# The second layer of an early-fusion model: row-wise work by blocks of 128 tokens, one unrolled program by images

### Which function is being tuned?

```
x  = layernorm(h2)                        # h2 = h1 + gate * y0[slot]
xr = x * rsqrt(mean(x * x) + 1e-6) * norm_scale
uvb = silu(xr @ W1 + b1)                  # 128 -> 640
u, v, base = split(uvb, [256, 256, 128])
q = base * gamma[0] + beta[0];  k = base * gamma[1] + beta[1]
s = rope(q @ k.T / 128)                   # rotary on the 142 x 142 scores
o = (u * (relu(s) ** 2 @ v)) @ W2 + b2
h3 = h2 + x + o
r3 = h3 + layernorm(h3);  xf = layernorm(layernorm(h3)) * gamma + beta
```

### What does the change do?

`layer1` is written anew. Row-wise work goes by blocks of 128 tokens of the 9,088 (71 blocks, in 18 groups of up to four), whatever image a token belongs to. Transposed tokens and the three projections that have tokens along the free axis (`xrT`, `bT`, `uT`) have a place in SBUF for all tokens, and the projections take 512 tokens at a time. Scores, v and the product with v stay by image. The loop and the two merged programs give way to one unrolled program with one image a step; work of a group is placed at a fixed distance in steps from the group's first or last image. Applying the per-row factors (`xr`, `hb`, `r3`, `xf`) and making q and k moves from VectorE to ScalarE, one activation with scale and bias each. GpSimd makes the factors for a group of four blocks at once. Slots and gates stay in SBUF from the routing phase, so the table in DRAM, its store and its load go away. The core of the diff:

```diff
-L1N = 4
+LEAD, HBR = 10, 6
...
-        gate = sb("gate", [128, NT])
+        gate = net.gates
...
-            sp.wait_ge(s("rows_ready"), 1)
-            sp.dma_start(io["slot_gate"].rearrange("g (j p) -> j g p", p=128), rows_f[:]).then_inc(s("tables_stored"), 16)
...
-        ps = [ctx.enter_context(nc.psum_tensor(f"l1_ps{l}", [128, 2, 512], F32)) for l in range(L1N)]
+        wide = [ctx.enter_context(nc.psum_tensor(f"l1_wide{k}", [128, GW], F32)) for k in range(3)]
+        vps = [ctx.enter_context(nc.psum_tensor(f"l1_vps{k}", [128, 512], F32)) for k in range(2)]
+        sps = [ctx.enter_context(nc.psum_tensor(f"l1_sps{k}", [128, 512], F32)) for k in range(2)]
+        ops = ctx.enter_context(nc.psum_tensor("l1_ops", [128, 512], F32))
...
+        xrT = sb("xrT", [D, N])
+        bT = sb("bT", [D, N])
+        uT = sb("uT", [D, 2, N])
+        qT, kT = sb("qT", [D, 3, T]), sb("kT", [D, 3, T])
+        vb = sb("vb", [TH, 2, 2, EX])
+        v = sb("v", [TH, 3, 2, EX])
...
+        def group_of(i):
+            return (T * (i + 1) - 1) // GW
+        def image_of(g):
+            return GW * g // T
+        def last_image(g):
+            return min(B - 1, (GW * (g + 1) - 1) // T)
+        def due(step, first_step, rel):
+            return [g for g in range(NG) if max(first_step(g), 0) + rel == step]
...
+        STEPS = range(-LEAD, B + 9)
...
+            def gather(g, b):
...
+                gp.indirect_dma_start(y[:, g % 2, b], None, io["y0"], bass.IndirectOffsetOnAxis(slots[:, GB * g + b:GB * g + b + 1], 0)).then_inc(gathered[g % 2], 16)
...
+            def scales_a(g):
+                k = g % 2
...
+                gp.tensor_tensor(pw_a[:, k], pw_a[:, k], neg_half[:], ALU.pow).then_inc(s("pw_a"), 1)
+                done(pool, "pw_a", g + 1)
+                gp.tensor_scalar(sx[:, k], pw_a[:, k, 1], consts["ns"][:], None, ALU.mult).then_inc(s("sx"), 1)
+                gp.tensor_tensor(bh[:, k], nm_a[:, k], pw_a[:, k, 0], ALU.mult)
+                gp.tensor_scalar(sh[:, k], pw_a[:, k, 0], 1.0, 1.0, ALU.mult, ALU.add)
+                done(pool, "sx", g + 1)
+                gp.tensor_tensor(bx[:, k], nm_a[:, k], sx[:, k], ALU.mult).then_inc(s("scales_a"), 1)
...
+            def rotate(i):
+                done(dve, "s_done", i + 1)
+                src = sps[i % 2][:TH, :2 * T].rearrange("p (u n) -> p u n", u=2)
+                v_.tensor_tensor(r1[:], src, consts["cosT"][:].unsqueeze(1).broadcast_to([TH, 2, T]), ALU.mult)
+                v_.tensor_tensor(r2[:], src, consts["sinT"][:].unsqueeze(1).broadcast_to([TH, 2, T]), ALU.mult).then_inc(s("r12"), 1)
+                done(dve, "r12", i + 1)
+                v_.tensor_tensor(rot[:, 0], r1[:, 0], r2[:, 1], ALU.subtract)
+                v_.tensor_tensor(rot[:, 1], r1[:, 1], r2[:, 0], ALU.add).then_inc(s("rot"), 1)
+                done(dve, "rot", i + 1)
+                done(dve, "o_done", i - 1)
+                v_.scalar_tensor_tensor(kern[:, i % 2], rot[:], 0.0, rot[:], ALU.max, ALU.mult).then_inc(s("kern"), 1)
...
+                if image(step + 1, step):
+                    rotate(step + 1)
+                if image(step + 2, step):
+                    i = step + 2
+                    done(dve, "v_done", i + 1)
+                    done(dve, "v", i - 1)
+                    v_.tensor_tensor(vb[:, i % 2], vps[i % 2][:TH, :].rearrange("p (u e) -> p u e", u=2), consts["b1v"][:], ALU.add).then_inc(s("vb"), 1)
+                for g in due(step, image_of, -8):
+                    residual(g)
+                    moments(h2, mv_a, pw_a, nm_a, g, "a", EPS_RMS)
+                for g in due(step, last_image, 2):
+                    n, k = blocks(g), g % 2
+                    done(dve, "out_done", g + 1)
+                    done(dve, "hb2", g + 1)
+                    if g >= 2:
+                        dve.wait_ge(r3_stored[k], 16 * (g // 2))
+                    v_.tensor_tensor(h3[:, k, :n], wide[2][:, :128 * n].rearrange("p (b d) -> p b d", b=n), hb[:, g % HBR, :n], ALU.add).then_inc(s("h3"), 1)
+                    done(dve, "h3", g + 1)
+                    moments(h3, mv_b, pw_b, nm_b, g, "b", EPS_LN)
+                for g in due(step, last_image, 5):
+                    n, k = blocks(g), g % 2
+                    done(dve, "x3", GB * g + n)
+                    v_.tensor_tensor(xf[:, k, :n], xf[:, k, :n], consts["gamma"][:].unsqueeze(1).broadcast_to([128, n, D]), ALU.mult).then_inc(s("xg"), 1)
+                if image(step, step):
+                    i = step
+                    done(dve, "o_done", i + 1)
+                    done(dve, "uT", group_of(i) + 1)
+                    part = uT[:, :, T * i:T * i + T]
+                    v_.tensor_tensor(part, ops[:, :2 * T].rearrange("p (c n) -> p c n", c=2), part, ALU.mult).then_inc(s("uo"), 1)
...
         @block.scalar
         def _(act):
             a_ = nc.scalar.activation
             act.wait_ge(s("consts_loaded"), nconst)
+            for step in STEPS:
+                if image(step + 2, step):
+                    i = step + 2
+                    mine = bT[:, T * i:T * i + T]
+                    done(act, "bT", group_of(i) + 1)
+                    done(act, "s_done", i - 2)
+                    a_(qT[:, i % 3], mine, ACT.Identity, bias=consts["gb"][:, 1:2], scale=consts["gb"][:, 0:1])
+                    a_(kT[:, i % 3], mine, ACT.Identity, bias=consts["gb"][:, 3:4], scale=consts["gb"][:, 2:3]).then_inc(s("qk"), 1)
+                for g in due(step, image_of, -6):
+                    done(act, "scales_a", g + 1)
+                    done(act, "xr_transposed", g - 1)
+                    settle(act)
+                    for b in range(blocks(g)):
+                        a_(xr[:, g % 2, b], h2[:, g % 2, b], ACT.Identity, bias=bx[:, g % 2, b:b + 1], scale=sx[:, g % 2, b:b + 1]).then_inc(s("xr"), 1)
+                    done(act, "h3", g - HBR + 1)
+                    for b in range(blocks(g)):
+                        a_(hb[:, g % HBR, b], h2[:, g % 2, b], ACT.Identity, bias=bh[:, g % 2, b:b + 1], scale=sh[:, g % 2, b:b + 1]).then_inc(s("hb"), 1)
+                for g in due(step, image_of, -5):
+                    w, n = GW * g, 128 * blocks(g)
+                    done(act, "xr_transposed", g + 1)
+                    a_(xrT[:, w:w + n], wide[0][:, :n], ACT.Copy).then_inc(s("xrT"), 1)
+                for g in due(step, image_of, -4):
+                    w, n = GW * g, 128 * blocks(g)
+                    done(act, "b_done", g + 1)
+                    a_(bT[:, w:w + n], wide[1][:, :n], ACT.Silu, bias=consts["b1c"][:, 2:3]).then_inc(s("bT"), 1)
+                    done(act, "u0_done", g + 1)
+                    a_(uT[:, 0, w:w + n], wide[0][:, :n], ACT.Silu, bias=consts["b1c"][:, 0:1]).then_inc(s("u0"), 1)
+                for g in due(step, image_of, -3):
+                    w, n = GW * g, 128 * blocks(g)
+                    done(act, "u1_done", g + 1)
+                    a_(uT[:, 1, w:w + n], wide[1][:, :n], ACT.Silu, bias=consts["b1c"][:, 1:2]).then_inc(s("uT"), 1)
+                if image(step + 2, step):
+                    i = step + 2
+                    done(act, "vb", i + 1)
+                    done(act, "o_done", i - 2)
+                    a_(v[:, i % 3], vb[:, i % 2], ACT.Silu).then_inc(s("v"), 1)
+                for g in due(step, last_image, 4):
+                    k = g % 2
+                    done(act, "scales_b", g + 1)
+                    if g >= 2:
+                        act.wait_ge(xf_stored[k], 16 * (g // 2))
+                    settle(act)
+                    for b in range(blocks(g)):
+                        a_(xf[:, k, b], h3[:, k, b], ACT.Identity, bias=bc[:, k, b:b + 1], scale=pw_b[:, k, 1, b:b + 1]).then_inc(s("x3"), 1)
+                    done(act, "x3", GB * g + blocks(g))
+                    for b in range(blocks(g)):
+                        a_(h3[:, k, b], h3[:, k, b], ACT.Identity, bias=br[:, k, b:b + 1], scale=sr[:, k, b:b + 1]).then_inc(s("r3"), 1)
         @block.tensor
         def _(pe):
             mm, tr = nc.tensor.matmul, nc.tensor.transpose
+            w1, w2 = consts["w1"], consts["w2"]
             pe.wait_ge(s("consts_loaded"), nconst)
+            for step in STEPS:
+                if image(step + 1, step):
+                    i = step + 1
+                    done(pe, "qk", i + 1)
+                    done(pe, "r12", i - 1)
                     for u in range(2):
+                        ins = mm(sps[i % 2][:TH, T * u:T * u + T], kT[:, i % 3, TH * u:TH * u + TH], qT[:, i % 3], start=True, stop=True)
+                    ins.then_inc(s("s_done"), 1)
+                if image(step + 2, step):
+                    i = step + 2
+                    done(pe, "xrT", group_of(i) + 1)
+                    done(pe, "vb", i - 1)
+                    for u in range(2):
+                        at = T * i + TH * u
```

(145 more changed lines are left out.)

221 lines of the change are left out of this document (38 added, 183 removed).

### What does the profiler show before the change?

One profiled execution on the slowest core, in us unless ns is written; L12 is line 12 of the kernel. 1 busy time (PEld: TensorE's weight loads), 2 busy tenths in 40 slices (PEclk: granted clock), 3 DMA queues, 4 the chain that ended last, 5 costly groups with the idle time before them and its releaser, 6 DMA issues. The chain is left out here.

```text
span 4869.0 us, 67352 instructions
## 1 busy us (share of the span) xinstructions
PE 3080.0 (63%) x18427; PEld 2509.4 (52%) x18427; DVE 2703.7 (56%) x8277; ACT 1805.6 (37%) x6716; POOL 2084.0 (43%) x3351
## 2 busy tenths in 40 slices
PE   5778888888888888888874085555555521132320
PEld 2367677767777777777754075444444410122220
DVE  0045655666565555555646053656565664499981
ACT  0034444444444444534532043111111100599870
POOL 0023333333333332342330501777777603687766
PEclk9967877887787777777875587666666655555555
DMA  9600000000000000000001221001000012222214
GB/s 337 161 6 8 8 5 8 8 8 5 7 8 6 7 8 7 6 8 6 6 7 48 72 91 47 20 21 22 21 22 22 20 67 64 71 73 71 68 53 115
DMA packets 238133, 197.46 MB, mean 41 GB/s; under 512 B 37789, under 2 KB 226995, under 8 KB 233290
## 3 DMA queue, kind: packets, MB, share of 16 engines
q1 hardware_dynamic: 193306, 151.93, 10.9%
q0 software_dynamic: 27296, 19.18, 1.7%
q10 hardware_dynamic: 17344, 23.63, 1.4%
HBM read 130.97 MB, written 65.68 MB: 40 GB/s over the span
## 5 line engine op out<-in xcount | busy, mean ns | idle before, releaser
L383 POOL TENSOR_SCALAR l_rstd<-l_mv 71x2 f32<-71x2 f32 x192 | 39.5, 206 | 1123.7 <-DVE l_mv L441 1118.6
L697 PE MATMUL l_ps<-l_c_ident,l_P 114*71 114x114 f32 x2560 | 422.3, 329 | 123.2 <-DVE l_P L464 101.3
L697 PEld LDWEIGHTS l_ps<-l_c_ident,l_P 114*71 114x71 f32 x2560 | 360.3, 186 | 185.6 <-DVE l_P L464 127.9
L1496 ACT ACTIVATE f_pieces<-f_hn,f_shift,f_slope 128x128 f32<-128x128 f32 x1088 | 428.8, 486 | 0.0
L1468 POOL TENSOR_SCALAR f_pieces<-f_hn,f_slope,f_shift 128x128 f32<-128x128 f32 x850 | 378.2, 466 | 0.0
L470 ACT ACTIVATE l_PT<-l_ps 71x342 f32<-71x342 f32 (+1 forms) x512 | 178.7, 404 | 380.3 <-PE l_ps L697 379.9
L455 DVE TENSOR_REDUCE l_nb<-l_ps 114x3 f32<-114x426 f32 (+1 forms) x512 | 239.8, 519 | 115.1 <-PE l_ps L690 100.6
L686 PE MATMUL l_ps<-l_kT,l_q 64*114 64x142 f32 x1280 | 294.7, 401 | 10.0 <-DVE l_PT L470 9.9
L470 DVE COPY l_PT<-l_ps 71x342 f32<-71x342 f32 (+1 forms) x512 | 202.2, 444 | 166.0 <-PE l_ps L697 162.9
L631 ACT ACTIVATE l_P<-l_ps,l_nb,l_rq 114x142 f32<-114x142 f32 x640 | 288.8, 476 | 13.5 <-DVE l_nb L544 13.5
L686 PEld LDWEIGHTS l_ps<-l_kT,l_q 64*114 64x114 f32 x1280 | 253.9, 263 | 44.2 <-issue 43.7
(11 more groups left out here) (266 smaller groups left out, 8446.0 us busy)
## 6 DMA issues: line engine op xcount, KB each, us to landing
pt_x<-in_x SPq DMA_DIRECT2D x24, 1568.0 KB
f_w<-in_f_w SPq DMA_DIRECT2D x136, 144.5 KB
sorted<-pt_zeros ACTq DMA_DIRECT2D x13, 1024.0 KB
l_h<-h SPq DMA_DIRECT2D x128, 71.0 KB
f_x<-sorted SPq DMA_DIRECT2D x34, 256.0 KB
y<-f_y SPq DMA_DIRECT2D x34, 256.0 KB
f_x<-sorted SPq DMA_DIRECT2D x80, 64.0 KB
y<-f_y SPq DMA_DIRECT2D x80, 64.0 KB
```

The source lines that it names most:

```text
L697: ins = tr(ps[l][:TH, bank, CR * i:CR * i + CR], P[:, l, c0 + i, TH * khalf:TH * khalf + TH], ident[:CR, :CR])
L1496: return a_(dst, src, ACT.Identity, scale=a, bias=b)
```

### What were the times without the change?

| what | value |
|---|---|
| time, median of 3 runs (lowest, highest) | 4875.8 us (4863.63, 4897.81) |
| the profiled execution's own time, its span | 4870.87 us, 4869.0 us |
| busy over the span: TensorE, VectorE, ScalarE, GpSimd | 3080.0, 2703.7, 1805.6, 2084.0 us |
| second layer: first constant load issued, from the span's start | 2987.50 us |

### What was expected?

TensorE, near 6.9 us per image, was to be fullest; with 1 us hand-overs, 8 us times 64 is 512, plus 50 for ends, against 873 plus 15: about 325 us less, so 4550 us, range 4450 to 4650.

### What happened to the run time?

New time over old: 0.8974, so faster.

The kernel takes 4384.7 us, the median of four runs (4363.6 to 4408.1), against 4886.8 us for the kernel before in the same sessions (4863.6 to 4909.9). The ratio is 0.8974, 95% interval [0.8908, 0.9039]: about 502 us less, where 325 were forecast.

A forecast was written before the change was run, and what follows sets the result against it.

The forecast's parts named there:

- The direction: Whole kernel: faster by about 325 us; chance of faster by over 1% 0.92, within 1% 0.03, slower by over 1% 0.05.
- the factors' chain: Second layer: VectorE waits 7.5 us per image pair for GpSimd's factors, TensorE 6.8 us for normalised rows; the change shortens this.
- the slow case of one after the other: Second layer: a step's TensorE, VectorE and ScalarE parts do not overlap, 16 us per image, kernel about 5070 us; slower 0.05.
- TensorE near 6.9 us per image at the granted clock of 0.63, now the fullest engine: Second layer: TensorE falls from 7.7 us, as the last product's 71 blocks save 0.8 us per image, and becomes the fullest engine.
- a term that the prediction put at nothing: TensorE in the second layer: scores, v and projections are kept, with no saving counted for the projections.
- 8 us per image: Second layer's new rate, with TensorE near 6.9 us and same-step hand-overs 1 us; 64 images take 512 us.
- the ends: Filling and draining the second layer: some 50 us after the change, about 15 us before.
- 1 us per image: Second layer: same-step hand-overs, normalise to transpose and copy to projection, put at 1 us per image.
- What sets the rate is a chain from engine to engine: Second layer before the change: no engine is full; waits between engines set 13.6 us per image, 873 us for 64.
- GpSimd's share: Second layer: GpSimd loses 57 of 128 gathers, about 106 of 237.8 us at 1858 ns each; under 5 us per image.
- The busy times per image of VectorE: Second layer: VectorE loses both normalisations and the products with q's and k's factors to ScalarE; 5 us, and 4 for ScalarE.

### Why was the prediction wrong?

**The main cause of the measured outcome.** The second layer fell from 932 to 437 us because the change lifted several limits that lay close behind one another. The largest single part is the height of VectorE's row-wise operations: blocks of 128 rows in place of halves of 71, little more than half as many operations, each as long as before (281 and 349 ns against 282 and 343). With the row-wise work of the new layer, and q and k, put back on VectorE, the row-wise work in halves of 64 rows and the rest left as it is, the layer took 729 us, with VectorE 91% busy. With the same work on VectorE in blocks of 128 it took 484 us, and with ScalarE applying the factors, as in the kernel after, 437. So height is worth about 246 us there, and the move to ScalarE 47. The other part is GpSimd's queue together with the wait for its factors. In the kernel before, with the gathers taken away, the layer fell by 140 us, with VectorE's wait for the factors cut by 129, with both by 216, to 716 us, where VectorE was 89% busy. The 292 us that come from one end and the 216 from the other make 508, near the 495 measured. They start from different kernels, so they need not add up exactly, and the 216 is probably too small: in that run VectorE's same instructions were busy 62 us longer than in the kernel before. Two parts of the new layer count as well, and lie within these figures: with moments and factors made in the step that uses them it took 58 us more, and with each gather split in two 54 more, in one execution.

**What was right.** The direction, and that the factors' chain and the amount of work would both shrink. Engines did overlap from step to step, so the slow case of one after the other did not come (by the prediction's own terms it is 5062 us, not 5070: 16 us times 64 and 50, less 888, above 4875.8).

**"TensorE near 6.9 us per image at the granted clock of 0.63, now the fullest engine": this is the step that failed.** It took the clock of the old layer, and for the projections also their old cost. Measured are 4.6 us at 0.86; TensorE was the fullest engine, but 73% busy. The clock is the larger part. The product's matmul form (71 by 128, 142 columns) shows it; its duration, min/median/max in ns, in the kernel before:

```profile
L2007 PE MATMUL l_ps<-l_kern,l_v x512: 282/442/607, 3048.8 to 3893.6; 71*128 71x142 f32 x171
```

in the kernel after:

```profile
L2004 PE MATMUL l_ops<-l_kern,l_v x512: 282/284/556, 3018.9 to 3390.0; 71*128 71x142 f32 x171
```

and in the kernel after with row work in halves of 64 rows on VectorE, where TensorE runs the same program as after:

```profile
L2011 PE MATMUL l_ops<-l_kern,l_v x512: 282/442/578, 3078.9 to 3717.8; 71*128 71x142 f32 x171
```

The minimum of 282 ns is TensorE's upper level of clock, 2.4 GHz, and 442 ns its lower one, 1.2 GHz: from 3200 to 3215 us of the kernel after, at a granted clock of 1.00, 24 instructions of this form took a median 283 ns, and from 3245 to 3250 us, at 0.50, four took 444 ns. The same instructions took a median 442 ns when VectorE kept TensorE waiting (granted clock 0.66) and 284 ns when it waited less (0.86). Here a slow clock was thus a consequence of the waits: TensorE's program was the same in both, and the waits were not. The Trainium skill, page "TensorE: Matmul & The Clock Gate", section "What's actually happening", says that the lower level is the default and that activity lifts it; these three rows agree.

The rest is work. In the run with halves of 64 rows, near the old clock, TensorE was busy 168.8 us in 300 us for 28.25 images (226 product instructions), 6.0 us per image. So of the 2.3 us between 6.9 and 4.6 about 0.9 is work and 1.4 the clock. Most of the 0.9 is a term that the prediction put at nothing: the projections go by 512 columns in place of 142. Over 300 us, in the kernel before (first row) and in that run (the other three):

```profile
L1989 PE MATMUL l_ps<-l_xrT,l_c_w 128*128 128x142 f32 x132 | 37.4, 455 | 0.0
L1990 PE MATMUL l_wide<-l_xrT,l_c_w 128*128 128x512 f32 x16 | 9.6, 689 | 0.0
L1991 PE MATMUL l_wide<-l_xrT,l_c_w 128*128 128x512 f32 x16 | 8.2, 592 | 0.0
L1995 PE MATMUL l_wide<-l_xrT,l_c_w 128*128 128x512 f32 x14 | 7.9, 643 | 1.2 <-ACT l_bT L1947 1.1
```

That is 1.70 us per image before (22 images) and 0.91 in that run.

**"8 us per image" and the ends.** From the first product to the last the 64 images took 371 us, not 512: 141 us less than forecast. In these 371 us TensorE was busy 281 us, where 6.9 us per image make 442, and idle 90, where 1 us per image makes 64. By the same measure the kernel before took 845 us from the first product to the last and 87 us for its ends, where 873 and 15 were put: together 932 and not 888, 44 us more to lose. The ends after are 437 - 371 = 66 us, not 50. Together 141 + 44 - 16 = 169 us, which is the miss: 495 us measured against 326 forecast, the difference of 888 and 512 + 50 = 562.

**"What sets the rate is a chain from engine to engine".** Half right. In the kernel before VectorE did wait 7.5 us per pair of images for GpSimd's factors, but with the gathers taken away this wait fell to 0.9 us (12.2 us in 13 times): in GpSimd's program the factors stood behind gathers and additions. And with no wait for factors GpSimd itself was full, at 11.5 us per image: in 300 us it was busy 253 us, issued gathers for 31 and waited for no other engine. In the kernel before it was busy 221 of 300 us, 74%, and yet near its limit, since issuing gathers and one wait for VectorE filled most of the rest:

```profile
POOL l_rstd_b L1799 <- DVE l_mv L1857: 41.8, 11, 3.8
POOL l_y L1794 <- issue: 24.8, 44, 1.1
```

**GpSimd's share.** GpSimd's gathers were to fall by about 106 of 237.8 us, at the same time for each; they fell by 166, because one of 128 rows takes 948 ns where one of 71 rows took 1820. The busy times per image of VectorE (5 us forecast, 4.2 measured) and ScalarE (4 and 3.7) came close.

### What carries over to other kernels?

When a change makes the engine that would become the limit wait less, work out its time at the clock that it will then be granted, too: the bounds are its instructions' median under waits and their minimum. Row-wise work belongs on all 128 partitions, even where the tokens of one item do not fill them, since VectorE took as long for 64 rows as for 128 (291 and 281 ns, 358 and 349 ns). And before an engine at 74%, like GpSimd here, is called free, add its issue time and ask what waits in its queue behind other work: cut the work and the wait one at a time, then both.

### What did the hardware show that was not expected?

A gather of 71 rows took a median 1820 ns of GpSimd and 160 packets (7040 packets for 44 gathers), one of 128 rows 948 ns and 32 packets (1152 for 36). Split gathers of the new layer took 912 ns for 64 rows, 1118 for 57 and 1826 for 71. So the time does not follow the number of rows. The Trainium skill, page "DMA: Bandwidth & Descriptors", section "Why a DMA increments its semaphore by 16 and not by 1", says that a transfer is spread over the largest number of DMA engines up to 16 that divides the outer sizes of both its sides. Worked out from that, as an estimate, it is 16 engines for 64 or 128 rows, 3 for 57 and 1 for 71. The order of the measured times agrees with that; that this is the cause was not tried apart.

TensorE's clock followed the waits of a program that did not change: the granted clock was 0.86 in the new layer, 0.79 with its row work on VectorE, and 0.66 with that in half height.

VectorE's operations took another time when GpSimd's work beside them was changed. In the kernel before without its gathers the same 1742 instructions of VectorE were busy 574 us instead of 504, and one form of 142 columns took a mean 649 ns instead of 336 when the wait for the factors was cut too. Whether GpSimd's own work was the cause was not tried.
